# Products of a pair of chunks in one VectorE instruction, with fewer and larger buffers

## The edit

VectorE makes both blocks of a product pair in one instruction of 128x4096 elements, where it makes all of both and no buffer order asks for two: ten of the sixteen pairs of a usual group. The ring z becomes four slots of a whole pair in place of seven of a block. To make room, rep holds one pair at a time, and the tile sq is dropped: the chunk copy and the squares use x0_t. In C GpSimd makes one row of the last block in place of two. ScalarE writes the two tiles of the second arrangement in the order 1, 0, and VectorE waits for both tiles of a pair at once.

```diff
-ZR = 7
+ZR = 4
...
-HALF_STEPS = [s for s in range(4, STEPS) if s % 4 == 2 and s // 4 < G - 2]
+FROM = T - 1
+PART_STEPS = [s for s in range(4, STEPS) if s % 4 == 2 and s // 4 < G - 2]
...
-        sq = sb("sq", [P, N])
-        rep = sb("rep", [P, PAIRS, 2 * N])
-        z = sb("z", [P, ZR, T, N])
+        rep = sb("rep", [P, 2 * N])
+        z = sb("z", [P, ZR, T, 2 * N])
...
+        def dve_parts(s, j):
+            if j == 3:
+                return [(0,)] if s in POOL_STEPS else [(1,), (0,)]
+            return [(0,), (1,)] if j == 2 and s in POOL_STEPS else [(0, 1)]
...
             def load_rep(g, p):
-                if g == 1:
-                    sp.wait_ge(z_ready, z_counts[0, p, "l0", (T - 1, 1)[p]])
-                elif g > 1:
-                    sp.wait_ge(zp_ready, pool_made[g - 1, p, "l0", 1])
+                if (g, p) == (1, 0):
+                    sp.wait_ge(z_ready, z_counts[0, 0, "l0", T - 1])
+                elif g > 0:
+                    sp.wait_ge(zp_ready, pool_made[g - 1 + p, 1 - p, "l0", 1])
...
                 load_rep(g, 0)
                 load_half(g, 0, 0)
-                if g == 1:
-                    sp.wait_ge(blocks_used, used[0, 1, "l0"])
-                else:
-                    sp.wait_ge(squares_done, g - 1)
                 sp.dma_start(*chunk_copy(g)).then_inc(x0_by_chunk, DMA)
+                load_half(g, 1, 0)
                 load_rep(g, 1)
-                load_half(g, 1, 0)
                 load_half(g, 0, 1)
                 load_half(g, 1, 1)
...
             def last_block(s):
-                first = T // 2 if s in HALF_STEPS else 0
+                first = FROM if s in PART_STEPS else 0
...
             def x0_out(g):
+                if g > 1:
+                    act.wait_ge(squares_done, g - 1)
...
             def slot_free(s, arr, c):
                 if s > 0:
-                    last = (s - 1, 2 + arr, c)
-                    act.wait_ge(z_ready, z_counts[last if last in dve_made else (s - 1, arr, c)])
+                    pool_makes_it = (arr, c) == (1, 1) and s - 1 in POOL_STEPS
+                    act.wait_ge(z_ready, z_counts[s - 1, arr if pool_makes_it else 2 + arr, c])
...
-                for c in range(2):
+                for c in (1, 0):
                     slot_free(s, 1, c)
...
-            def products(s, j, c):
+            def products(s, j):
                 i, arr = j // 2, j % 2
...
                 if i == 0:
-                    dve.wait_ge(xk_ready, 4 * s + 2 * arr + c + 1)
-                room((s, j, c))
-                last = T // 2 if (s, j, c) in pool_made else T
-                n = cols(s // 4)
-                nc.vector.tensor_tensor(
-                    block_at((s, j, c))[:, 0:last], of_chunk(x0_b[:, at, 0:last], s // 4, c),
-                    xk[:, 2 * arr + c, 0:n].unsqueeze(1).to_broadcast([P, last, n]), ALU.mult,
-                ).then_inc(z_ready, 1)
+                    dve.wait_ge(xk_ready, 4 * s + 2 * arr + 2)
+                room((s, j))
+                for chunks in dve_parts(s, j):
+                    first, after = chunks[0], chunks[-1] + 1
+                    last = FROM if (j, chunks) == (3, (1,)) and s in PART_STEPS else T
+                    nc.vector.tensor_tensor(
+                        pair_at((s, j))[:, 0:last, first * n:after * n].rearrange("p t (c n) -> p t c n", n=n),
+                        x0_b[:, at, 0:last, first * n:after * n].rearrange("p t (c n) -> p t c n", n=n),
+                        xk[:, 2 * arr + first:2 * arr + after, 0:n].unsqueeze(1).to_broadcast([P, last, after - first, n]),
+                        ALU.mult,
+                    ).then_inc(z_ready, 1)
```

More of the change, by code:

```diff
@@ L81, in build @@
         h1 = sb("h1", [P, F1 // P, P])
-        w_sq_first = h1[:, 0:2].rearrange("p i (c k) -> p (i c) k", k=H)
+        sq_first = h1[:].rearrange("p i b -> p (i b)")
         h2 = sb("h2", [P, F2 // P, P])
+        w_sq_first = h2[:].rearrange("p i (c k) -> p (i c) k", k=H)
         y_s = sb("y_s", [1, P])
@@ L137, in build @@
                 if s == 0 and j % 2 == 0:
-                    for c in range(2):
-                        dve_made[0, j // 2, "l0", c] = len(dve_made) + 1
-                    for part in range(T if j == 0 else 2):
+                    dve_made[0, j // 2, "l0"] = len(dve_made) + 1
+                    for t in range(T):
                         z_count += 1
[L142 to L146, removed]
+                        z_counts[0, j // 2, "l0", t] = z_count
+                dve_made[s, j] = len(dve_made) + 1
+                for chunks in dve_parts(s, j):
+                    z_count += 1
+                    for c in chunks:
                         z_counts[s, j, c] = z_count
+                z_counts[s, j] = z_count
         for g in range(G):
@@ L153, in build @@
                             pool_made[g + 1, what, "l0", c] = len(pool_made) + 1
-                elif 4 * g + "-BCDA".index(what) in POOL_STEPS + HALF_STEPS:
+                elif 4 * g + "-BCDA".index(what) in POOL_STEPS + PART_STEPS:
                     pool_made[4 * g + "-BCDA".index(what), 3, 1] = len(pool_made) + 1
@@ L165, in build, with group_of, pair_at @@
                 used[g + 1, 1, "l0"] = len(used) + 1
-        dve_used = [used[b[:-1]] for b in dve_made]
+        dve_used = [used[b] for b in dve_made]
         pool_used = [used[b[:-1]] for b in pool_made]
-        COPY_STEPS = sorted(POOL_STEPS + HALF_STEPS)
-        def block_at(b):
-            return z[:, (dve_made[b] - 1) % ZR, :, 0:cols(group_of(b))]
+        COPY_STEPS = sorted(POOL_STEPS + PART_STEPS)
+        def group_of(b):
+            return b[0] if b[2] == "l0" else b[0] // 4
+        def pair_at(b):
+            return z[:, (dve_made[b] - 1) % ZR]
         def pool_block_at(b):
             return zp[:, (pool_made[b] - 1) % PR, :, 0:cols(group_of(b))]
-        def group_of(b):
-            return b[0] if b[2] == "l0" else b[0] // 4
         def rows_of(b, t):
-            if b not in pool_made or b in dve_made and t < T // 2:
-                return block_at(b)[:, t]
-            return pool_block_at(b)[:, t]
+            if b in pool_made and not (b[0] in PART_STEPS and b[2] != "l0" and t < FROM):
+                return pool_block_at(b)[:, t]
+            return of_chunk(pair_at(b[:-1])[:, t], group_of(b), b[-1])
         def half_of(g, p, i):
@@ L215, in rep_copy @@
             n, row = cols(g), CHUNKS * cols(g)
-            return rep[:, p, 0:2 * n], of_x0(g, 19 * row + 2 * p * n, [[row, M], [4 * row, 4], [1, 2 * n]])
+            to = zp[:, PR - 1].rearrange("p t n -> p (t n)") if (g, p) == (0, 1) else rep
+            return to[:, 0:2 * n], of_x0(g, 19 * row + 2 * p * n, [[row, M], [4 * row, 4], [1, 2 * n]])
         def chunk_copy(g):
             n, row = cols(g), CHUNKS * cols(g)
-            return sq[:, 0:n], of_x0(g, 0, [[n, CHUNKS], [row, M], [1, n]])
+            return x0_t[:, 0:n], of_x0(g, 0, [[n, CHUNKS], [row, M], [1, n]])
         def row_copy(g, p, i, t):
@@ L246, in load_half @@
                     s, j = 4 * (n // 4) + 2 + n % 2, 2 * (n % 4 // 2) + 1
-                    sp.wait_ge(z_ready, z_counts[s, j, 1 if (s, j, 1) in dve_made else 0])
+                    sp.wait_ge(z_ready, z_counts[s, j])
                     if (s, j, 1) in pool_made:
@@ L340, in layer0 @@
                         pool_block_at((g, p, "l0", c)), of_chunk(x0_b[:, at], g, c),
-                        of_chunk(rep[:, p], g, c).unsqueeze(1).to_broadcast([P, T, cols(g)]), ALU.mult,
+                        of_chunk(rep, g, c).unsqueeze(1).to_broadcast([P, T, cols(g)]), ALU.mult,
                     ).then_inc(zp_ready, 1)
@@ L403, in blocks_ready @@
                 for b in blocks:
-                    if b in dve_made:
-                        pe.wait_ge(z_ready, z_counts[b])
+                    if b[:-1] in dve_made:
+                        pe.wait_ge(z_ready, z_counts[b[:-1]])
                     if b in pool_made:
@@ L420, in layer0 @@
                         nc.tensor.matmul(
-                            to[H * c:H * (c + 1)], w_sq_first[:, 2 * p + c], sq[:, 0:cols(0)], start=True, stop=False)
-                if g + p > 0:
+                            to[H * c:H * (c + 1)], w_sq_first[:, 2 * p + c], sq_first[:, 0:cols(0)], start=True, stop=False)
+                if g > 0:
                     blocks_ready((g, p, "l0", 0), (g, p, "l0", 1))
                 for t in range(T):
-                    if g + p == 0:
+                    if g == 0:
                         pe.wait_ge(z_ready, z_counts[g, p, "l0", t])
@@ L442, in squares @@
                         last = nc.tensor.matmul(
-                            acc[H * c:H * (c + 1), BANK[0][p], 0:cols(g)], w_sq[rows, c], sq[rows, 0:cols(g)],
+                            acc[H * c:H * (c + 1), BANK[0][p], 0:cols(g)], w_sq[rows, c], x0_t[rows, 0:cols(g)],
                             start=(p == 1), stop=(p == 0))
@@ L547, in square @@
                 if g == 0:
```

(54 more changed lines are left out.)

## What the kernel has to compute

```python
e = stack([tbl_m[ids[:, m]] for m in range(32)], axis=1)        # (2048, 32, 16)
x0 = xk = e
outs = []
for W in (W0, W1, W2):                                          # (32, 32, 64), (32, 64, 64), (32, 64, 64)
    xk = relu(einsum('bmd,bhd,mhk->bkd', x0, xk, W))            # (2048, 64, 16)
    outs.append(sum(xk, axis=2))
h = concatenate(outs + [dense_ctx], axis=1)                     # (2048, 208)
h = relu(h @ W_top1 + b_top1)
h = relu(h @ W_top2 + b_top2)
y = h @ W_top3
```

## Baseline

| what | value |
|---|---|
| time, median of 3 runs | 1193.45 us (1193.32 to 1194.31) |
| time of the profiled execution | 1196.08 us |
| span of the profiled execution | 1194.0 us |
| TensorE matmul busy | 1115.3 us (93%), 5376 instructions |
| VectorE busy | 1102.0 us (92%), 532 instructions |
| ScalarE busy | 773.4 us (65%), 1281 instructions |
| GpSimd busy | 954.3 us (80%), 626 instructions |
| chain that ended last | PE 75%; DVE 12%; issue 6%; POOL 4% |
| VectorE's products, line 722 | x477, 1039.3 us |
| GpSimd's first-layer products, line 339 | x60, 272.9 us, 4573 ns each |
| GpSimd's last blocks, line 353 | x48, 191.2 us, 3984 ns each |

### Its profile

The page is one execution under the profiler, slowest core; times in us unless marked ns, Lnnn a source line. Parts: engine busy times, 40 slices in busy tenths (PEclk is TensorE's granted clock), DMA queues, the critical chain, the costliest instruction groups (busy, mean ns, idle before and its releaser), DMA issues.

```text
span 1194.0 us, 14708 instructions
## 1 busy us (share of the span) xinstructions
PE 1115.3 (93%) x5376; PEld 413.5 (35%) x5376; DVE 1102.0 (92%) x532; ACT 773.4 (65%) x1281; POOL 954.3 (80%) x626
## 2 busy tenths in 40 slices
PE   0178999999999999999999999999999999999997
PEld 0023334343433434343333433333333333334334
DVE  0089999999999999999999999999999999998993
ACT  0046676766767576676857677586757757675871
POOL 7777889888888888888898888889888888957420
PEclk9989999999999999999999999999999999999997
DMA  3466536264643716464371736456272645526100
GB/s 97 122 224 182 171 89 210 67 198 146 193 159 89 228 55 196 140 202 150 112 235 32 222 108 206 145 144 209 60 210 87 206 146 162 189 73 213 62 1 0
DMA packets 67026, 171.35 MB, mean 144 GB/s; under 512 B 14380, under 2 KB 23484, under 8 KB 66956
## 3 DMA queue, kind: packets, MB, share of 16 engines
q1 hardware_dynamic: 49244, 161.74, 39.4%
q0 software_dynamic: 16384, 4.23, 5.6%
q10 hardware_dynamic: 1328, 4.47, 1.0%
HBM read 161.98 MB, written 8.40 MB: 143 GB/s over the span
## 4 chain that ended last, share of the span: by engine, by line
PE 75%; DVE 12%; issue 6%; POOL 4%; DMA 1%; ACT 1%; DVEq 0%; SPq 0%; ACTq 0%
PE acc L469 60%; DVE z L722 11%; PE acc L428 8%; PE stage L493 3%; POOL looked_up L323 3%; PE stage L482 2%; PE acc L442 1%; PE stage L483 1%; POOL zp L353 1%; PE stage L399 1%; DMA x_b<-x_scratch 1%; ACT xk L573 1%; PE stage L502 0%; ACT xk L579 0%; DVE z L741 0%
## 5 line engine op out<-in xcount | busy, mean ns | idle before, releaser
L722 DVE TENSOR_TENSOR z<-x_b,xk 128x2048 f32<-128x2048 f32 (+1 forms) x477 | 1039.3, 2248 | 12.6 <-ACT xk L573 12.2
L469 PE MATMUL acc<-z,w_cin 128*64 128x512 f32 x3764 | 899.2, 596 | 13.0 <-DVE z L722 7.3
L323 POOL DMA_INDIRECT looked_up<-tbl,idx x512 | 490.2, 957 | 149.0 <-issue 142.7
L469 PEld LDWEIGHTS acc<-z,w_cin 128*64 128x64 f32 x3764 | 294.1, 137 | 585.3 <-issue 556.9
L579 ACT ACTIVATE xk<-acc 32x512 f32<-32x512 f32 x512 | 288.8, 564 | 41.8 <-DVE z L722 34.9
L339 POOL TENSOR_TENSOR zp<-x_b,rep 128x2048 f32<-128x2048 f32 x60 | 272.9, 4573 | 11.3 <-PE acc L469 4.6
L573 ACT ACTIVATE xk<-acc 64x512 f32<-64x512 f32 x256 | 145.6, 569 | 165.8 <-PE acc L442 67.3
L353 POOL TENSOR_TENSOR zp<-x_b,xk_pool 128x2048 f32<-128x2048 f32 (+1 forms) x48 | 191.2, 3984 | 50.3 <-ACT xk_pool L587 17.1
L469 PE MATMUL acc<-zp,w_cin 128*64 128x512 f32 x332 | 150.5, 593 | 0.0
L607 ACT ACTIVATE zs<-acc 64x512 f32<-64x512 f32 x128 | 135.4, 1058 | 6.5 <-ACT y_s L645 4.6
L587 ACT ACTIVATE xk_pool<-acc 32x512 f32<-32x512 f32 x192 | 113.2, 590 | 2.9
(11 more groups left out here) (29 smaller groups left out, 221.8 us busy)
## 6 DMA issues: line engine op xcount, KB each, us to landing
x_b<-x_scratch SPq DMA_DIRECT2D x248, 512.0 KB, 8.2
rep<-x_scratch SPq DMA_DIRECT2D x32, 512.0 KB, 4.8
looked_up<-tbl,idx POOLq DMA_INDIRECT x512, 2.5
x_scratch<-x_t SPq DMA_DIRECT2D x31, 256.0 KB
x_b<-x_scratch ACTq DMA_DIRECT2D x8, 512.0 KB, 15.1
sq<-x_scratch SPq DMA_DIRECT2D x15, 256.0 KB
w_cin<-w SPq DMA_DIRECT2D x2, 512.0 KB, 4.2
wt_s<-wt SPq DMA_DIRECT2D x1, 512.0 KB, 6.1
```

Source lines behind the costliest of these rows:

```text
L323: pool.indirect_dma_start(out=looked_up[0:SIZES[g], g % 2, m * D:(m + 1) * D], out_offset=None, in_=tables[m], in_offset=bass.IndirectOffs ...
L469: last = nc.tensor.matmul(to[H * c:H * (c + 1)], w_cin[:, layer - 1, k], rows_of((s, j, c), u), start=(k == 0), stop=(k == KT - 1))
L722: nc.vector.tensor_tensor(block_at((s, j, c))[:, 0:last], of_chunk(x0_b[:, at, 0:last], s // 4, c), xk[:, 2 * arr + c, 0:n].unsqueeze(1).t ...
```

## On the chip

The kernel needs nearly the same time, 0.37% less.

The changed kernel takes 1189.46 us (median of 6 runs, 1187.52 to 1189.81) where the kernel before took 1194.26 us in the same comparison (6 runs, 1193.32 to 1195.82): a ratio of 0.9963, 95% interval 0.9950 to 0.9976. It is faster, by 4.8 us in the medians.

A forecast was written before the change was run, and what follows sets the result against it. TensorE was taken as first limit, VectorE just behind. Of about 3 us less VectorE work, 1 to 2 us lay on the path; against later starts of double instructions this summed to about 1 us gained, 1192.4 us, range 1187 to 1197 us.

The forecast's parts named there:

- The row taken from GpSimd shortens an engine that isn't the limit: In C, GpSimd's share shrinks from two rows of four to one; claimed to shorten an engine that isn't the limit.
- TensorE is saturated from 300 us on: Windows from 300 us: TensorE busy 148.10 then 150.00 of 150 us, so cheaper VectorE pays only where TensorE still waits.
- What an instruction costs: VectorE products: one instruction fewer saves about 65 ns, ten per group 0.65 us; the row adds 0.54, net 0.1 us.
- What that saving is worth: About 3 us of VectorE work in all, of which 1 to 2 us fall before TensorE is saturated.
- The later start of a double instruction: VectorE waits for two ScalarE tiles instead of one, 1.15 us later, counting where it already waits, above all step 0.
- The opposite case: Later start hits all ten VectorE waits, last groups wait for the single buffer: 10 x 1.15 less 3 us, 1201 us.
- The buffers: Four double slots hold as much as eight blocks against seven; the single second-factor buffer is refilled while GpSimd issues look-ups.

The follow-up runs named there:

- the other order of transfers: Kernel before, with the load of pair 1's second factors issued after the rows of pair 1: ratio 0.9996, interval 0.9983 to 1.0009 (1191.81 us, 11 runs).

## Afterwards

### Why the prediction was right in range and direction, and wrong in size

**The main cause.** A group of samples lasts as long as the slowest of three engines needs for it. In the kernel before these were GpSimd 69.26 us, TensorE 68.74 and VectorE 68.39. The change took one row step of 512 elements from GpSimd (2.38 to 1.30 us), which brought GpSimd to 68.3 us, and gave it to VectorE; the double instructions paid for it there and left VectorE at 68.28. From 302 us on all groups then took TensorE's own 68.74 us. The row alone does not do it. With the row alone added to the kernel before, VectorE's group was 68.92 us and the kernel was slower, 1.0024 times the time before (interval 1.0010 to 1.0039). With the double instructions but two rows for GpSimd, the last groups were 69.28 us and the ratio was 0.9983 (0.9973 to 0.9994). With both it was 0.9963 (0.9950 to 0.9976) and, measured again, 0.9966 (0.9953 to 0.9979). The two ratios with and without the row were not measured side by side, and their intervals overlap a little; that the row counts rests also on the traces. In all four profiled executions with two rows, TensorE's last transposes stand 8.3 us behind GpSimd's block before them, and in all four with one row 12.0 to 13.0 us.

**"The row taken from GpSimd shortens an engine that isn't the limit": wrong, and the step that failed.** The prediction gave the row nothing, and the page before shows GpSimd busy for only 80% of the span. That share leaves out the pauses of 0.3 us between look-ups, 142.7 us in sum, which nothing filled in any run. Without a wait GpSimd's group was 69.26 us, 0.52 longer than TensorE's. With the row given back to it in the changed kernel, the last transposes came 2.2 us later and the ratio was 0.9983 in place of 0.9966.

**"TensorE is saturated from 300 us on": right only for 580 to 786 us.** TensorE was busy for 150.00 of 150 us from 600 us on, but for 149.39 in 900:1050, at 69.26 us a group. Busy time hardly tells the matmuls of a starved stretch from those of a full one. The distance from one group to the next showed the 0.5 us a group that the busy time hid.

**What an instruction costs: right.** The forecast was 65 ns saved for each instruction fewer, 0.65 us a group, 0.54 us for the row, 0.1 net. Ten pairs put back into two instructions lengthened VectorE's group from 68.28 to 68.92 us, 0.64; the net effect of the change was 68.39 to 68.28. The Trainium skill, "VectorE: DVE Perf Modes", in its section on the TRN2 errata, gives (N + 151) / 0.96 ns for a float32 addition of two tensors, checked there at 512 and 2048 elements. Carried over to the multiplication of 4096 elements here, that would be an estimate of 4424 ns, and the trace has 4407. Of two instructions made into one, 141 ns are saved in their durations (2 x 2274 less 4407) but only 64 ns in the group, as the start of an instruction lies under the end of the one before it: instructions of 2278 ns follow each other every 2209 ns.

**What that saving is worth: right where two rows stay, too low with the row moved.** The prediction valued VectorE's cheaper work at 1 to 2 us, all of it in the start. With two rows left to GpSimd the double instructions took the ratio from 0.9993 to 0.9983, some 1 us, and the intervals overlap (0.9983 to 1.0004 and 0.9973 to 0.9994). The start hints at the same size: the fourth transposes stand at 232.56 to 233.84 us in the three profiled runs with double instructions, and at 233.46 to 235.44 in the five without. With one row the same instructions were worth 0.4%, since they kept VectorE under TensorE: with pairs in two instructions the changed kernel took 1.0010 times the time before (0.9998 to 1.0021).

**The later start of a double instruction: right that it exists, small.** In the first step VectorE waited 4.14 us for ScalarE's tiles where it had waited 3.38, and 0.21 us more before the next pair. In the later groups VectorE has slack for it, and TensorE did not wait. The opposite case, in which each of ten waits costs 1.15 us more, did not come about; its sum, 11.5 less 3 us on the time before, is 1202 us and not 1201.

**The buffers: right.** With row and instructions undone and the ring, the single buffer and the order of transfers kept, the ratio was 0.9993 (0.9983 to 1.0004).

In sum the prediction of 1192.4 us expected about 1 us of gain, with a change of at most 0.2% as the likeliest, and 4.8 us or 0.37% were measured (1189.46 us). That this lies inside the range of 1187 to 1197 us is the width of the range and not the mechanism: about half of the gain, from 0.9983 to 0.9966, hangs on the row that the prediction had put at nothing.

### What to carry to other kernels

In a kernel that repeats itself, measure for each engine the distance between two marks in a stretch where it waits for nobody, and compare these lengths; the busy share hides pauses that can't be used. When two engines stand within one per cent of the limit, as here, work moved from one to the other can cost time unless the receiver is given room at the same time, so the parts must be tried together as well as alone. An engine with a longer group and a lead binds only late in the run, so look at the last groups, not at the middle; until it is shortened, it can take back what others win earlier.

### What the runs showed of the hardware

Look-ups by indirect DMA hold GpSimd for 0.94 us each with 0.30 us between them, which no other work filled: 32 of them make 39.7 us of a group of 69 us. The times of one kernel spread more from run to run than one comparison of six runs showed: the kernel before lay between 1193.32 and 1195.82 us there and between 1189.61 and 1194.78 in 35 later runs. In the traces the start differs too: from the third transposes to the fourth were 70.14 us in the kernel before, 70.68 in the changed one and 73.40 with the other order of transfers. In that last run the granted clock was 0.89 in 165:180, between its two levels, after a window in which TensorE had been busy for 12.11 of 15 us. With row and instructions undone it was 0.89 there as well, after 13.80 of 15 us. The changed kernel kept 1.00 there, after 13.32.
